# A gated cross-attention block on 8 cores: projections in plain fp32, keys and queries produced transposed

## The chip, the cores and the metric

The kernel runs on one Trainium2 chip with all 8 cores, one sequence of the batch on each core, and no data passes between cores. Every core reads all the weights. The metric is the device time in microseconds (us) of the slowest core, from launch to end. In the text, PE is TensorE (its weight loads, PEld, overlap its products), DVE is VectorE, ACT is ScalarE, POOL is GpSimd and SP is SyncE, which here only issues DMAs.

## The reference, cut to what matters

Per core there are 128 tokens of width 512, and a context of 128 tokens. Attention has 32 query heads and 8 key/value heads (8 groups of four query heads), each of width 128.

```
x = x + tanh(g_xattn) * xattn(layernorm(x), ctx, ctx, mask)
x = x + tanh(g_ffn)   * ffn(layernorm(x))

xattn(query, key, value, mask):
    q = rope(query @ wq)            # wq 512 x 4096, fp32
    k = rope(key @ wk)              # wk 512 x 1024
    v = value @ wv                  # wv 512 x 1024
    w = softmax(where(mask, q k^T / sqrt(128), -1e9))
    return (w v) @ wo               # wo 4096 x 512
ffn(x):                             # 512 -> 1792 -> 512, int4 weights with scales per 128 inputs
    return (silu(x Wg^T) * (x Wu^T)) Wd^T
rope(x) = x * cos + concat(-x2, x1) * sin      # x1, x2: the two halves of a head
```

## The kernel before

The attention part is one loop `for n in range(KV)` over the 8 groups. For each group three pieces of weights of 512 KB come from memory: piece 0 holds keys and values (`KEYS_VALUES`), pieces 1 and 2 hold the queries (`QUERIES`). SP loads them in order (`load_qkv`, L213) and behind those of group g + 1 the two pieces of the output weights of group g (`load_wo`, L220) and one piece of the down weights of the feed-forward part (`load_down`, L224). POOL loads a piece of the gate and up weights (L603) each time that a group's keys and values are done, from group 2 on; their source is int32 and they are cast to bf16 on the way. Each engine works through its own list in the order in which it is written, and waits on semaphores.

A projection is a product in three passes. ACT rounds a piece of weights to fp32r (`weights_hi`, L251), DVE subtracts that from the raw piece (`weights_lo`, L424), and PE multiplies high by high, low by high and high by low (`project`, L653) with the tokens as the stationary operand. `raw_qkv` has 6 slots, that is two groups, and a slot is free when DVE has made `w_lo` from it. The context and the normalised x are split in the same way. The results lie in PSUM with tokens as rows. DVE applies the rotation to them (`times_cos` L470, `times_sin` L476, the sum L535), then PE transposes the five heads (`turn_qk`, L679), and ACT copies them with the scale into `qkT` (`copy_qkT`, L283).

Attention of one group then goes through `score` (PE, L689), `mask_scores` and `row_maximum` (DVE, L497 and L503), `exponentials` (ACT, L313), `invert_sums` (DVE, L508), `normalise_probs` (ACT, L321), `turn_probs` (PE, L697), `copy_probs` (ACT, L290), `attend` (PE, L702), `copy_attended` (ACT, L304) and `output_product` (PE, L720), which adds up over all groups in one bank. In iteration n PE does the projections of group n, the scores of group n - 1 and the probabilities and output product of group n - 2. Between them stand two products that spread scales of the down weights (`spread_scales`, L711), which DVE multiplies into them (`scale_down`, L457). After the loop the last group goes through the same steps in two halves. Then x is normalised again, 72 and 24 products with zeros keep PE busy meanwhile (`keep_clock`, L659), and the feed-forward part runs to the end (L779 to L786).

At the start 64 such products with zeros run while x and the context arrive. The identity (L607), the rotation table (L608), the mask (L609), the two gains (L610, L611) and the scales are loaded from the POOL and ACT queues at once.

Of the kernel before, what the change touches and what calls it, by code (L numbers as in the profile page):

```python
# [39 lines left out]
P = 128  # L40
# [14 lines left out]
QKV_SLOTS, WO_SLOTS = 6, 6  # L55
V_BUFFERS = 3
# [13 lines left out]
def rope_table():  # L70

    inv = (1.0 / np.float32(ROPE_BASE) ** (np.arange(0, DH, 2, dtype=np.float32) / np.float32(DH))).astype(np.float32)
    ang = np.arange(S, dtype=np.float32)[:, None] * inv[None, :]
    cos, sin = np.cos(ang), np.sin(ang)
    return np.concatenate([cos, -sin, sin], axis=1).astype(np.float32)


def split3(hi_a, lo_a, hi_b, lo_b):

    return ((hi_a, hi_b), (hi_a, lo_b), (lo_a, hi_b))  # L80


def build(nc, x_d, ctx_d, mask_d, gx_d, gf_d, wqkv_d, wo_d, gate_up_d, down_d, gate_up_s_d, down_s_d, rope_d, ident_d, out_d):
    with ExitStack() as stack:
# [8 lines left out]
        xT_hi, xT_lo = sb("xT_hi", [P, KT, S], F32R), sb("xT_lo", [P, KT, S], F32R)  # L93
        cT = sb("cT", [P, KT, S])
        cT_hi, cT_lo = sb("cT_hi", [P, KT, S], F32R), sb("cT_lo", [P, KT, S], F32R)
        ident, rope = sb("ident", [P, P]), sb("rope", [P, 3, HALF])
# [5 lines left out]
        raw_qkv, wo_w = sb("raw_qkv", [P, QKV_SLOTS, PIECE]), sb("wo_w", [P, WO_SLOTS, PIECE])  # L102
        w_hi, w_lo = sb("w_hi", [P, 2, QKV_PIECES, PIECE], F32R), sb("w_lo", [P, 2, QKV_PIECES, PIECE], F32R)

        rope_a, rope_b, qkT = sb("rope_a", [P, 2, QKW]), sb("rope_b", [P, QKW]), sb("qkT", [P, QKW])
# [12 lines left out]
        partial = raw_qkv[:, 0:2, :].rearrange("p a (t r k c) -> p a t r k c", t=2, r=2, k=2)  # L118
# [7 lines left out]
        ps_q, ps_kv, ps_k, ps_v = flat[:, 0:QW], flat[:, QW:PW], flat[:, QW:QKW], flat[:, QKW:PW]  # L126
        ps_qkT = flat[:, 2 * 512:2 * 512 + QKW]

        ps_s, ps_pT = (ps[:, 4, :], ps[:, 1, :]), (ps[:, 5, :], ps[:, 0, :])
        ps_oT, ps_last_oT = ps[:, 5, :], (ps[:, 6, :], ps[:, 3, :])  # L130
        ps_scale = ps[:, 6, :]
        ps_y, ps_idle = ps[:, 7, :], ps[:, 4, 0:P]

        ps_xT = ps[:, 0, :].rearrange("p (k t) -> p k t", k=KT)
# [13 lines left out]
        ln_step, zeros_set, eps_set, std_done, x_normed, x_turned, xT_hi_done, xT_lo_done = sem("ln_step"), sem("zeros_set"), sem("eps_set"), sem("std_done"), sem("x_normed"), sem("x_turned"), sem("xT_hi_done"), sem("xT_lo_done")  # L148
        cT_hi_done, cT_lo_done, allow_done, gains_done = sem("cT_hi_done"), sem("cT_lo_done"), sem("allow_done"), sem("gains_done")

        w_lo_done = [sem(f"w_lo_done{piece}") for piece in range(QKV_PIECES)]
        w_hi_done = sem("w_hi_done")
        q_done, kv_done, rotated, roped = sem("q_done"), sem("kv_done"), sem("rotated"), sem("roped")
        qk_turned, qkT_done, v_done = sem("qk_turned"), sem("qkT_done"), sem("v_done")
# [15 lines left out]
        def keys_values_of(w, g, kt):  # L170
            return w[:, g % 2, KEYS_VALUES, kt * 2 * DH:(kt + 1) * 2 * DH]

        def queries_of(w, g, kt):
            return w[:, g % 2, QUERIES[kt // HK], kt % HK * QW:(kt % HK + 1) * QW]
# [11 lines left out]
        def bank_of(banks, heads):  # L186

            return banks[1 if heads[0] else 0][:, columns(heads)]

        def attended_bank(g, heads):  # L190

            if g < KV - 2:
                return ps_oT
            return ps_last_oT[0] if g == KV - 2 else bank_of(ps_last_oT, heads)
# [4 lines left out]

        hi_order = [(0, piece) for piece in range(QKV_PIECES)] + [(1, KEYS_VALUES)]  # L200
# [6 lines left out]
        def _(sp):  # L207
# [19 lines left out]
            for piece in range(QKV_PIECES):  # L227
                load_qkv(0, piece)
# [610 lines left out]
```

## Time and profile before

| | us |
|---|---|
| median of 3 runs | 172.67 (171.81 to 172.72) |
| the profiled execution, its own time | 172.71 |
| its span on the slowest core (core 4) | 170.9 |
| spans of the eight cores | 159.3 to 170.9 |
| loop over the groups, to the end of the last iteration | 123.7 |
| end of the last output product | 136.7 |

| engine | busy, share of the span |
|---|---|
| PE | 137.7 us, 81% |
| DVE | 98.9 us, 58% |
| ACT | 88.3 us, 52% |
| POOL | 17.1 us, 10% |

The span is what the trace covers; the time of the run is 1.8 us longer. A busy share is an average over stages that have different limits, so the chain of waits (which work released which, from the last instruction back to the first) and the slices of the span say more than the totals. In the slices each digit is a fortieth of the span, 4.27 us, in tenths. The clock row is the TensorE clock granted: 9 stands for 2.4 GHz, and 5 for 1.2 GHz.

### The profile page before, as it was taken

Reading aid. Unit: us, or ns where it says so; the run is one execution under the profiler, and the core shown is the slowest. Engines: PE = TensorE matmul, PEld = TensorE weight load, DVE = VectorE, ACT = ScalarE, POOL = GpSimd, SP = SyncE. Lnnn points to the kernel's source line nnn. Section 1 sums busy time; section 2 is a strip of 40 time slices with the busy share of each in tenths; the row PEclk is TensorE's granted clock in tenths of the full one; section 3 lists DMA queues with packets and bytes.
Section 4 is the critical chain, followed back from the end, with each engine's and each line's share of the span. In section 5 each row is a group of like instructions: output and inputs, shape, how many; then the busy total and the mean of one; then the engine's idle time right before and its main releaser. Section 6 shows DMA issues by size and latency. Waiting matters only on the chain.

```text
span 170.9 us, 2380 instructions; the slowest of 8 cores (159.3 to 170.9 us)
## 1 busy us (share of the span) xinstructions
PE 137.7 (81%) x844; PEld 102.1 (60%) x844; DVE 98.9 (58%) x200; ACT 88.3 (52%) x228; POOL 17.1 (10%) x26
## 2 busy tenths in 40 slices
PE   7757528918999980499999139999979999999992
PEld 7755417907758650476875137777544499966640
DVE  2456796938568900847982073843732075999731
ACT  3239508078279104845930394543655446999700
POOL 7330000010001000000100100010000000535200
PEclk9978955895799999569999965999999999999999
DMA  3999999999925999996199997039500000000001
GB/s 104 264 301 275 327 334 360 351 336 250 282 98 126 249 206 317 239 335 250 26 301 190 329 247 261 0 123 267 104 0 0 4 0 4 6 0 0 4 0 61
DMA packets 8483, 29.59 MB, mean 173 GB/s; under 512 B 1068, under 2 KB 1084, under 8 KB 8472
## 3 DMA queue, kind: packets, MB, share of 16 engines
q1 hardware_dynamic: 7056, 25.17, 44.4%
q0 software_dynamic: 1216, 3.96, 14.1%
q10 hardware_dynamic: 200, 0.32, 0.6%
q8 instruction: 7, 0.11, 0.3%
q14 instruction: 4, 0.03, 0.1%
HBM read 32.85 MB, written 0.26 MB: 194 GB/s over the span
## 4 chain that ended last, share of the span: by engine, by line
PE 47%; DMA 33%; ACT 7%; DVE 5%; issue 3%; SPq 2%; POOL 1%; ACTq 0%; DVEq 0%
DMA raw_qkv<-in_wqkv 33%; PE ps L720 12%; PE ps L653 10%; PE ps L786 7%; PE ps L779 3%; ACT probs L313 3%; PE ps L659 3%; PE ps L702 3%; PE ps L689 3%; PE ps L679 2%; PE ps L697 2%; DVE raw_qkv L564 2%; PE ps L711 1%; ACT w_hi L251 1%; DVE w_lo L424 1%
## 5 line engine op out<-in xcount | busy, mean ns | idle before, releaser
L251 ACT ACTIVATE w_hi<-raw_qkv 128x1024 fp32r<-128x1024 f32 x24 | 25.3, 1053 | 37.2 <-DMA raw_qkv<-in_wqkv 37.2
L424 DVE TENSOR_TENSOR w_lo<-raw_qkv,w_hi 128x1024 fp32r<-128x1024 f32 x24 | 29.1, 1216 | 4.7 <-ACT w_hi L251 4.7
L720 PE MATMUL ps<-wo_w,oT 128*128 128x512 f32 x64 | 29.4, 594 | 0.7 <-ACT oT L304 0.7
L697 PE MATMUL ps<-ident,probs 128*128 128x128 f32 x32 | 6.6, 334 | 18.1 <-ACT probs L321 17.8
L720 PEld LDWEIGHTS ps<-wo_w,oT 128*128 128x128 f32 x64 | 11.9, 190 | 12.2 <-issue 10.1
L564 DVE SCALAR_TENSOR_TENSOR raw_qkv<-ps,gate_up_s,raw_qkv 128x128 f32<-128x128 f32 x56 | 15.4, 342 | 3.4 <-ACT raw_qkv L372 3.3
L653 PE MATMUL ps<-w_hi,xT_hi 128*128 128x512 f32 x32 | 16.0, 501 | 1.2 <-DVE xT_lo L436 1.2
L697 PEld LDWEIGHTS ps<-ident,probs 128*128 128x128 f32 x32 | 4.5, 169 | 20.0 <-ACT probs L321 18.4
L372 ACT ACTIVATE raw_qkv<-ps,gate_up_s 128x128 f32<-128x128 f32 x56 | 15.1, 391 | 2.6 <-PE ps L779 2.6
L508 DVE RECIPROCAL inv_sum<-row_sum 128x4 f32<-128x4 f32 (+1 forms) x9 | 1.6, 175 | 25.5 <-ACT probs L313 25.4
L457 DVE TENSOR_TENSOR down_w<-ps,down_w 128x512 f32<-128x512 f32 x14 | 9.6, 687 | 11.1 <-PE ps L711 11.1
L653 PE MATMUL ps<-w_hi,xT_lo 128*128 128x512 f32 x32 | 14.5, 454 | 0.0
L653 PE MATMUL ps<-w_lo,xT_hi 128*128 128x512 f32 x32 | 14.5, 453 | 0.0
L313 ACT ACTIVATE probs<-scores,neg_max 128x128 f32<-128x128 f32 x32 | 12.3, 386 | 3.6 <-DVE neg_max L503 3.6
L653 PE MATMUL ps<-w_hi,cT_hi 128*128 128x256 f32 x32 | 12.0, 376 | 2.4 <-DVE rope_b L476 1.9
L603 POOL DMA_DIRECT2D gate_up_w<-in_gate_up_q x7 | 3.7, 532 | 102.1 <-PE ps L653 102.1
L786 PE MATMUL ps<-down_w,hidden 128*128 128x512 f32 x28 | 12.9, 602 | 0.1
L659 PE MATMUL ps<-zeros 128*128 128x128 bf16 x160 | 12.3, 252 | 1.0 <-DVE zeros L427 1.0
L779 PE MATMUL ps<-fT_hi,gate_up_w 128*128 128x128 f16 x112 | 12.9, 219 | 0.0
L779 PE MATMUL ps<-fT_lo,gate_up_w 128*128 128x128 f16 x112 | 12.9, 219 | 0.0
L659 PEld LDWEIGHTS ps<-zeros 128*128 128x128 bf16 x160 | 11.9, 117 | 1.6 <-DVE zeros L427 1.0
L304 ACT ACTIVATE oT<-ps 128x512 f32<-128x512 f32 (+1 forms) x9 | 4.9, 550 | 13.5 <-PE ps L702 13.5
(75 smaller groups left out, 247.2 us busy)
## 6 DMA issues: line engine op xcount, KB each, us to landing
raw_qkv<-in_wqkv SPq DMA_DIRECT2D x24, 512.0 KB, 14.4
wo_w<-in_wo SPq DMA_DIRECT2D x16, 512.0 KB, 12.3
down_w<-in_down_q SPq DMA_DIRECT2D x7, 512.0 KB, 13.7
gate_up_w<-in_gate_up_q POOLq DMA_DIRECT2D x7, 512.0 KB, 10.0
cT<-in_ctx_t ACTq DMA_DIRECT2D x1, 256.0 KB, 5.7
x<-in_x SPq DMA_DIRECT2D x1, 256.0 KB, 5.5
y_out<-x SPq DMA_DIRECT2D x1, 256.0 KB, 2.0
rope<-in_rope POOLq DMA_DIRECT2D x1, 96.0 KB, 8.2
```

The lines of the kernel that those rows point to most:

```text
L251: nc.scalar.activation(w_hi[:, g % 2, piece, :], raw_qkv[:, i % QKV_SLOTS, :], ACT.Copy).then_inc(w_hi_done, 1)
L313: last = nc.scalar.activation(probs[:, h, :], scores[:, g % 2, h, :], ACT.Exp, bias=neg_max[:, g % 2, h:h + 1], accum_out=row_sum[:, g % 2 ...
L372: last = nc.scalar.activation(partial[:, j % 2, tile, r, k, :], gate_up_bank(j, u)[:, k, :], ACT.Copy, scale=gate_up_s[:, 2 * j + tile, r, ...
L424: nc.vector.tensor_tensor(w_lo[:, g % 2, piece, :], raw_qkv[:, i % QKV_SLOTS, :], w_hi[:, g % 2, piece, :].bitcast(F32), ALU.subtract).the ...
L457: nc.vector.tensor_tensor(down_w[:, t, :], ps_scale, down_w[:, t, :].bitcast(I32), ALU.mult).then_inc(down_scaled, 1)
L564: last = nc.vector.scalar_tensor_tensor(part, gate_up_bank(j, u)[:, 2 + k, :], gate_up_s[:, 2 * j + tile, r, 2 + k:3 + k], part, ALU.mult, ...
L653: last = nc.tensor.matmul(out, lhsT, rhs, start=(kt == 0 and i == 0), stop=(kt == KT - 1 and i == 2))
L659: nc.tensor.matmul(ps_idle, zeros[:], zeros[:], start=True, stop=True)
L697: last = nc.tensor.transpose(out[:, i * S:(i + 1) * S], probs[:, h, :], ident[:])
L720: last = nc.tensor.matmul(ps_y, oT[:, g % 2, h * DH:(h + 1) * DH], output_of(g, h), start=(g == 0 and h == 0), stop=(g == KV - 1 and h == ...
L779: last = nc.tensor.matmul(gate_up_bank(j, u)[:, k, :], gate_up_w[:, 2 * j + tile, r, k, :], part[:, k, :], start=(i == 0), stop=(i == 1))
L786: last = nc.tensor.matmul(ps_ffn, hidden[:, j % 2, tile, :], down_w[:, 2 * j + tile, :], start=(j == 0 and tile == 0), stop=(j == PAIRS - ...
```

## The change

The three-pass products are replaced by plain fp32 products. `weights_hi`, `weights_lo`, the splits of x and context, `turn_qk` and `copy_qkT` go away. The keys and the queries are computed with the weights as the stationary operand and the tokens moving, 128 columns at a time, so they come out already transposed (head width as rows); values stay as they were. The rotation now works on transposed heads: two operations over 64 rows each write the half-swapped product with the sine, one over 128 rows the product with the cosine, and one adds them into `qkT`; the scale rides along. Keys, queries and values have two sets of PSUM banks in turn. `qkv_w` has 9 slots instead of 6, a slot is free when PE has used it, and SP issues the pieces of group g + 2 ahead of the output weights of group g, instead of those of group g + 1. The probabilities and `attend` of group n - 1 stand in iteration n instead of n + 1. The identity comes from the ACT queue right behind the context; mask, gains and the gate scales are issued only when the second query piece of group 0 has landed, and the rows of down scales when x has been transposed. In iteration 1 the queries of group 1 stand ahead of the scores of group 0. The last two scale operations are moved behind the loop.

```diff
-QKV_SLOTS, WO_SLOTS = 6, 6
-V_BUFFERS = 3
+QKV_SLOTS, WO_SLOTS = 9, 6
+V_BUFFERS = 2
+AHEAD = 2
...
-                    sp.wait_ge(w_lo_done[piece], g - QKV_SLOTS // QKV_PIECES + 1)
+                    sp.wait_ge(kv_done if piece == KEYS_VALUES else q_done, g - QKV_SLOTS // QKV_PIECES + 1)
...
+            def rotate(g):
+
+                half_rows = slice(0, HALF), slice(HALF, P)
+                kq, turned = ps_kq[g % 2].rearrange("p (h s) -> p h s", s=S), rope_b[:].rearrange("p (h s) -> p h s", s=S)
+                dve.wait_ge(q_done, g + 1)
                 dve.wait_ge(v_done, g + 1)
...
+                for here, there in (half_rows, half_rows[::-1]):
+                    nc.vector.scalar_tensor_tensor(turned[there], kq[here], QK_SCALE, rope[here, 1, :].unsqueeze(1).broadcast_to((HALF, REP + 1, S)),
+                                                   ALU.mult, ALU.mult).then_inc(rotated, 1)
+                nc.vector.scalar_tensor_tensor(qkT[:].rearrange("p (h s) -> p h s", s=S), kq, QK_SCALE, rope[:, 0, :].unsqueeze(1).broadcast_to((P, REP + 1, S)),
+                                               ALU.mult, ALU.mult).then_inc(rotated, 1)
+                dve.wait_ge(rotated, 3 * (g + 1))
+                nc.vector.tensor_tensor(qkT[:], qkT[:], rope_b[:], ALU.add).then_inc(roped, 1)
...
+            pool.wait_ge(qkv_in[QUERIES[1]], 16)
             pool.dma_start(mask[:], mask_d).then_inc(mask_in, 16)
             pool.dma_start(gains[:, 0:1], gx_d.partition_broadcast(P)).then_inc(gains_in, 16)
...
+                for kt in range(KT):
+                    nc.tensor.matmul(ps_kq[g % 2][:, 0:DH], keys_values_of(g, kt, 0), cT[:, kt, :], start=(kt == 0), stop=(kt == KT - 1))
+                for kt in range(KT):
+                    last = nc.tensor.matmul(ps_v[g % 2], cT[:, kt, :], keys_values_of(g, kt, 1), start=(kt == 0), stop=(kt == KT - 1))
+                last.then_inc(kv_done, 1)
+
+            def queries(g):
+                for piece in QUERIES:
+                    i = g * QKV_PIECES + piece
+                    pe.wait_ge(qkv_in[i % QKV_SLOTS], 16 * (i // QKV_SLOTS + 1))
+                for h in range(REP):
+                    for kt in range(KT):
+                        last = nc.tensor.matmul(ps_kq[g % 2][:, (h + 1) * S:(h + 2) * S], queries_of(g, h, kt), xT[:, kt, :], start=(kt == 0), stop=(kt == KT - 1))
+                last.then_inc(q_done, 1)
```

Three places of the program show what moved. The first is SP's list, its loads from the down weights of group 1 on, before. `w_lo_done0` to `w_lo_done2` say that DVE has made the low part of piece 0 to 2, and `y_done` that an output product is complete.

```order
L224 DMA down_w<-in_down_q 128x1024
L213 DMA raw_qkv<-in_wqkv 128x1024 [waits w_lo_done0]
L213 DMA raw_qkv<-in_wqkv 128x1024 [waits w_lo_done1]
L213 DMA raw_qkv<-in_wqkv 128x1024 [waits w_lo_done2]
L220 DMA wo_w<-in_wo 128x1024 x2
L224 DMA down_w<-in_down_q 128x1024
L213 DMA raw_qkv<-in_wqkv 128x1024 [waits w_lo_done0]
L213 DMA raw_qkv<-in_wqkv 128x1024 [waits w_lo_done1]
L213 DMA raw_qkv<-in_wqkv 128x1024 [waits w_lo_done2]
L220 DMA wo_w<-in_wo 128x1024 [waits y_done] x2
```

The same place of SP's list in the changed kernel, from the start on; `kv_done` and `q_done` say that PE has finished the keys and values, or the queries, of a group.

```order
L209 DMA x<-in_x 128x512
L196 DMA qkv_w<-in_wqkv 128x1024 x9
L203 DMA wo_w<-in_wo 128x1024 x2
L207 DMA down_w<-in_down_q 128x1024
L196 DMA qkv_w<-in_wqkv 128x1024 [waits kv_done]
L196 DMA qkv_w<-in_wqkv 128x1024 [waits q_done] x2
L203 DMA wo_w<-in_wo 128x1024 x2
L207 DMA down_w<-in_down_q 128x1024
```

Nine pieces are issued without a wait where six were, and the first output weights, which need no wait in either kernel, stand behind three groups of projections instead of two.

The second place is ACT's list in iteration 2, before, from the last rounding of a piece in iteration 1 on (L251); `qkv_in` is the arrival of a piece.

```order
L251 ACTIVATE w_hi<-raw_qkv 128x1024 [waits kv_done,qkv_in3]
L313 ACTIVATE probs,row_sum<-scores,neg_max 128x128 [waits max_done]
L313 ACTIVATE probs,row_sum<-scores,neg_max 128x128 x3
L321 ACTIVATE probs<-probs,inv_sum 128x128 [waits inv_done]
L321 ACTIVATE probs<-probs,inv_sum 128x128 x3
L251 ACTIVATE w_hi<-raw_qkv 128x1024 [waits q_done,qkv_in4]
```

The same place in the changed kernel.

```order
L262 ACTIVATE v<-ps 128x128 [waits kv_done]
L278 ACTIVATE probs,row_sum<-scores,neg_max 128x128 [waits max_done]
L278 ACTIVATE probs,row_sum<-scores,neg_max 128x128 x3
L286 ACTIVATE probs<-probs,inv_sum 128x128 [waits inv_done]
L286 ACTIVATE probs<-probs,inv_sum 128x128 x3
L255 ACTIVATE pT<-ps 128x512 [waits p_turned]
```

No instruction of ACT waits for a piece of weights any more, and the copy of the probabilities of a group follows their exponentials directly.

The third place is PE's list in iteration 2, before, from the probabilities of group 0 on.

```order
L697 MATMUL ps<-ident,probs 128x128 x4
L679 MATMUL ps<-ident,rope_a 128x128 x5
L653 MATMUL ps<-w_hi,xT_hi 128x512
L653 MATMUL ps<-w_lo,xT_hi 128x512
L653 MATMUL ps<-w_hi,xT_lo 128x512
L653 MATMUL ps<-w_hi,xT_hi 128x512
L653 MATMUL ps<-w_lo,xT_hi 128x512
L653 MATMUL ps<-w_hi,xT_lo 128x512
L711 MATMUL ps<-s_parts,row_of 128x512
L702 MATMUL ps<-pT,v 128x512
L689 MATMUL ps<-qkT 128x128 x4
```

PE's list in the changed kernel, from the end of iteration 1 (the probabilities and `attend` of group 0) through iteration 2.

```order
L612 MATMUL ps<-ident,probs 128x128 x4
L617 MATMUL ps<-pT,v 128x512
L580 MATMUL ps<-cT,qkv_w 128x128 x4
L582 MATMUL ps<-qkv_w,cT 128x128 x4
L601 MATMUL ps<-qkT 128x128 x4
L626 MATMUL ps<-s_parts,row_of 128x512
L591 MATMUL ps<-xT,qkv_w 128x128 x16
L626 MATMUL ps<-s_parts,row_of 128x512
L635 MATMUL ps<-wo_w,oT 128x512 x3
L612 MATMUL ps<-ident,probs 128x128 x4
L635 MATMUL ps<-wo_w,oT 128x512
L617 MATMUL ps<-pT,v 128x512
```

The transposes of the heads are gone, the probabilities of a group come one iteration earlier and stand behind three of the four output products, and all projections are of 128 columns.

## Rows read from the trace of the kernel before

**Rows 1.** The page, first line and chain that ended last, by line.
```profile
span 170.9 us, 2380 instructions; the slowest of 8 cores (159.3 to 170.9 us)
...
DMA raw_qkv<-in_wqkv 33%; PE ps L720 12%; PE ps L653 10%; PE ps L786 7%; PE ps L779 3%; ACT probs L313 3%; PE ps L659 3%; PE ps L702 3%; PE ps L689 3%; PE ps L679 2%; PE ps L697 2%; DVE raw_qkv L564 2%; PE ps L711 1%; ACT w_hi L251 1%; DVE w_lo L424 1%
```

**Rows 2.** The page, 40 slices: PE busy, granted clock, DMA busy, GB/s.
```profile
PE   7757528918999980499999139999979999999992
...
PEclk9978955895799999569999965999999999999999
DMA  3999999999925999996199997039500000000001
GB/s 104 264 301 275 327 334 360 351 336 250 282 98 126 249 206 317 239 335 250 26 301 190 329 247 261 0 123 267 104 0 0 4 0 4 6 0 0 4 0 61
```

**Rows 3.** Chain of waits in time, the stretches of DMA: start us, us, what.
```profile
18.73 16.28 DMA raw_qkv<-in_wqkv
...
64.49 14.35 DMA raw_qkv<-in_wqkv
...
83.70 12.98 DMA raw_qkv<-in_wqkv
```

**Rows 4.** SP's timeline: start us, us, operation, tile, count.
```profile
28.23 4.53 SPq L213 DMA_DIRECT2D raw_qkv<-in_wqkv  x3
51.34 0.80 SPq L220 DMA_DIRECT2D wo_w<-in_wo  x2
...
64.49 2.07 SPq L213 DMA_DIRECT2D raw_qkv<-in_wqkv  x3
```

**Rows 5.** Chain of waits, iteration 7, which waits for nothing.
```profile
112.87 1.43 PE ps L653 x12
114.30 0.44 PE ps L697 x4
114.74 0.55 PE ps L679 x5
115.28 1.40 PE ps L653 x6
116.68 0.23 PE ps L711
116.91 0.86 PE ps L702 x2
117.77 0.89 PE ps L689 x8
...
120.29 3.43 PE ps L720 x8
```

**Rows 6.** Chain of waits, scores and probabilities of the last group, first idle products.
```profile
125.06 1.16 PE ps L689 x8
...
129.19 0.44 PE ps L697 x2
...
136.72 4.02 PE ps L659 x72
```

**Rows 7.** Groups of instructions: busy us, mean ns of one; idle before.
```profile
L313 ACT ACTIVATE probs<-scores,neg_max 128x128 f32<-128x128 f32 x32 | 12.3, 386 | 3.6 <-DVE neg_max L503 3.6
L689 PEld LDWEIGHTS ps<-qkT 128*128 128x128 f32 x64 | 8.7, 199 | 3.7 <-issue 2.9 <-ACT qkT L283 0.6
L497 DVE COPY_PREDICATED scores<-allowed,ps 128x512 f32<-128x512 uint8 x7 | 5.1, 731 | 1.0 <-PE ps L689 1.0
L535 DVE TENSOR_TENSOR rope_a<-rope_a,rope_b 128x640 f32<-128x640 f32 x8 | 6.4, 798 | 0.0
L549 DVE SCALAR_TENSOR_TENSOR x<-ps,gains,x 128x512 f32<-128x512 f32 x1 | 0.7, 749 | 6.9 <-PE ps L720 6.9
```

**Rows 8.** ACT's timeline, the second piece of group 1 (first query piece).
```profile
18.10 1.06 ACT L251 ACTIVATE w_hi<-raw_qkv 128x1024 fp32r<-128x1024 f32 x1 [0.72 <-DMA raw_qkv<-in_wqkv]
```

**Rows 9.** The page, DMA issues: KB each, us from issue to landing.
```profile
mask<-in_mask POOLq DMA_DIRECT2D x1, 64.0 KB, 8.7
```

More of the change, by code:

```diff
@@ L168, in build, with keys_values_of, queries_of @@
         ALL_HEADS, HALVES = range(REP), (range(HK), range(HK, REP))
[L170 to L174, printed above, removed]
+        def keys_values_of(g, kt, which):
+            first = kt * 2 * DH + which * DH
+            return qkv_w[:, g * QKV_PIECES % QKV_SLOTS, first:first + DH]
+        def queries_of(g, h, kt):
+            first = kt % HK * QW + h * DH
+            return qkv_w[:, (g * QKV_PIECES + QUERIES[kt // HK]) % QKV_SLOTS, first:first + DH]
         def output_of(g, h):
@@ L184, in count, with bank_of @@
             return g + 1 + (1 if heads[0] else 0)
[L186 to L194, printed above, removed]
+        def bank_of(bank, last_banks, g, heads):
+            if g < KV - 1:
+                return bank[:, columns(heads)]
+            return last_banks[1 if heads[0] else 0][:, columns(heads)]
         def gate_up_bank(j, u):
             return ps_gate_up[(4 * j + u) % len(ps_gate_up)]
-        hi_order = [(0, piece) for piece in range(QKV_PIECES)] + [(1, KEYS_VALUES)]
-        for n in range(KV - 1):
-            hi_order += [(n + 1, piece) for piece in QUERIES] + ([(n + 2, KEYS_VALUES)] if n + 2 < KV else [])
         block = stack.enter_context(nc.Block())
@@ L289, in copy_probs @@
                     act.wait_ge(o_done, g)
-                nc.scalar.activation(pT[:, columns(heads)], bank_of(ps_pT, heads), ACT.Copy).then_inc(pT_done, 1)
+                nc.scalar.activation(pT[:, columns(heads)], bank_of(ps_pT, ps_last_pT, g, heads), ACT.Copy).then_inc(pT_done, 1)
             def copy_values(g):
@@ L303, in copy_attended @@
                     act.wait_ge(y_done, g - 1)
[L304 removed]
+                nc.scalar.activation(oT[:, g % 2, columns(heads)], bank_of(ps_oT, ps_last_oT, g, heads), ACT.Copy).then_inc(oT_done, 1)
             def exponentials(g, heads=ALL_HEADS):
@@ L640, in turn_tokens @@
                 last.then_inc(done, 1)
-            def project(out, hi, lo, weights, g, tiles=range(KT)):
-                if weights is queries_of and tiles[0] == 0 and g >= 1:
-                    pe.wait_ge(rotated, 2 * g)
-                for kt in tiles:
-                    if weights is queries_of and kt % HK == 0:
-                        pe.wait_ge(w_lo_done[QUERIES[kt // HK]], g + 1)
-                    passes = split3(hi[:, kt, :], lo[:, kt, :], weights(w_hi, g, kt), weights(w_lo, g, kt))
-                    for i, (lhsT, rhs) in enumerate(passes):
-                        last = nc.tensor.matmul(out, lhsT, rhs, start=(kt == 0 and i == 0), stop=(kt == KT - 1 and i == 2))
-                return last
             def keep_clock(products):
@@ L684, in score @@
+            def score(g, heads=ALL_HEADS):
+                pe.wait_ge(roped, g + 1)
                 if g >= 1:
                     pe.wait_ge(masked, g)
-                out = bank_of(ps_s, heads)
+                out = bank_of(ps_s, ps_last_s, g, heads)
                 for i, h in enumerate(heads):
-                    last = nc.tensor.matmul(out[:, i * S:(i + 1) * S], qkT[:, h * DH:(h + 1) * DH], qkT[:, QW:QKW], start=True, stop=True)
+                    last = nc.tensor.matmul(out[:, i * S:(i + 1) * S], qkT[:, (h + 1) * S:(h + 2) * S], qkT[:, 0:S], start=True, stop=True)
```

236 lines of the change are left out of this document (79 added, 157 removed).

## The prediction, made before the changed kernel was run

> **What bounds the kernel now.** I read the chain of waits first. A third of it is one thing, the loads of the projection weights [rows 1]. In order of time these are stretches of 13 to 16 us, which end at 35.0, 78.8 and 96.7 us [rows 3]. The slices show what lies around them [rows 2]: PE falls to 1, 0 and 1 tenths in slices 8, 15 and 22 (34, 64 and 94 us), and the slice or two after each has a granted clock of 5 or 6 tenths, the 1.2 GHz level, though PE is full again. So each shortage is paid twice, once as idle time and once as slow products. Yet the DMA engines aren't full throughout: they drop to 2 and 5 tenths in slices 11 and 12, to 6 and 1 in 18 and 19, to 0 in slice 25. Weights come late because they are asked for late. SP had issued the pieces of group 4 from 28.2 us on, then stood at the output weights of group 3, which wait for an output product, until 51.3 us, and group 6 followed only at 64.5 us [rows 4]. ACT makes it worse. It works in order, and in its list the rounding of the next group's piece stands ahead of the exponentials of the previous one, so a late piece stops the softmax too.
>
> An iteration that waits for nothing shows the other limit. From 112.87 us PE goes without a gap through 1.43 + 0.44 + 0.55 + 1.40 + 0.23 + 0.86 + 0.89, then 1.40 and 0.23 again, and 3.43 us, 10.9 us in all [rows 5]. Eight of them are 87 us, while the loop ends at 123.7 us.
>
> **PE's work per group.** A plain fp32 product is recorded as two passes. The scores are four products of 128 columns, eight passes, in 0.89 us, so 0.111 us for a pass, with a new weight load for each [rows 5]. Keys and values are 8 such products and the queries 16. That is 48 passes, 5.34 us (1.78 and 3.56). They replace 1.43 + 2 x 1.40 + 0.55 = 4.78 us of split products and transposes, so PE gets 0.56 us more per group. An iteration is then 5.34 + 0.89 + 2 x 0.23 + 0.44 + 0.86 + 3.43 = 11.4 us at the full clock. The cost is certain and small; PE has nothing to hide it.
>
> **DVE and ACT.** The 24 roundings and 24 differences of weights vanish, with the splits of x and context, the copies of transposed heads and POOL's one. None of that time is itself a gain, since both engines have room; what counts is that no engine but PE waits for weights. DVE's new rotation is three operations of 640 columns and an add. The nearest rows are 0.75 us for such an operation of 512 columns from PSUM and 0.80 us for an add of 640 [rows 7]. I take 0.9 three times and 0.8, 3.5 us; the two on 64 rows can hardly cost less, since the columns are as many, and the trace has no operation that moves between the halves of the rows, so for the set I keep 2.4 to 5 us. Counted from the start of an iteration, the queries end at 1.78 + 0.89 + 0.23 + 3.56 = 6.5 us and the rotation at 10.0. The scores that need it stand at 11.4 + 1.8 = 13.2 us. It has 3.2 us to spare, so even the upper bound stays hidden.
>
> The softmax of a group is now wanted in the same iteration. Scores end at 2.7 us; masking 0.73 us, a maximum as long, four exponentials of 0.39 us and four normalisations about as long [rows 7], with the reciprocal 4.7 us, done at 7.4 us. PE wants it after 1.78 + 0.89 + 0.23 + 3.56 + 0.23 and three output products (2.57), at 9.3 us. Two microseconds to spare. The 0.6 us copy behind the transposes is covered by the fourth output product of 0.86 us.
>
> **Loads.** With 9 slots, freed by PE, piece by piece, the request for group n + 3 is made in iteration n, and output weights for group n + 1 at its end. Each has two iterations, some 23 us, against the 13 to 16 us that a load took in the crowd. So requests are never short, and what is left is the rate. Up to 29.9 us the slices hold 1965 x 4.27 = 8.4 MB [rows 2]; the start of the loads is hardly changed. There remain 29.6 - 8.4 - 0.3 (the result) = 20.9 MB. What rate full engines give once gate and up weights are in the mix, the slices with 9 tenths of DMA show: 13 to 17 and 20 to 23, on average 268 GB/s. At that 20.9 MB take 78.0 us, to 107.9 us, and I add 2 us for the last to land, 109.9.
>
> The Trainium skill (DMA: Bandwidth & Descriptors, Specifications) gives about 358 GB/s as a core's limit at the memory. The best slice, 360, agrees. By that estimate 20.9 MB would take 58 us and loads would bound nothing. The sum goes by the mean of the slices.
>
> **The start.** The first query piece of group 1 has landed at 18.1 us [rows 8], the second follows 512 KB or 1.6 us later, at 19.7. Moving mask, gains and scales behind takes 0.2 MB out of the way, 0.6 us. So the queries of group 1 run from 19.1 to 22.7 us, the scores of group 0 to 23.6. But the mask is now asked for when the queries of group 0 have landed, about two pieces before 18.1, less the 0.6: 14 us. It took 8.7 us [rows 9]; the comparison and the scale splits behind it on DVE take about 2 us, so masking can start at 24.6. That is a new wait of 1 us. It makes the softmax end at 29.3, and transposes, copy and attend (0.44 + 0.6 + 0.86) bring iteration 2 to 31 us. PE has then been idle for 5.7 us, and as after every such gap the next 4 us run at 1.2 GHz, which costs 2 us. Bounds for this stretch: 28 us, no slow clock, if the mask needs 4 us on its own; 34 us if it lands late.
>
> **The sum.** Iterations 2 to 7: 31 + 2 + 6 x 11.4 = 101.4 us. The last group: the first transposes start 4.1 us after its scores [rows 6], and three output products (2.57 us) hide in that. Then 0.22 + 0.86 + 0.22 + 0.23 + 0.86 + 0.23 + 3.43 = 6.05 us, end at 111.6 us. The last loads arrive at 109.9, and the last two output products (1.7 us) follow them: 111.6 as well. Two limits that meet hinder each other a little, so I take 112.5 us. The rest is not changed: from the end of the last output product, 136.7 us [rows 6], to the end of the span, 170.9, 34.2 us. Span 146.7 us, and with the 1.8 us around it 148.5 us. The profiled execution took 172.71 us, as good as the median of 172.67, so no correction.
>
> **The rivals.**
> A. As above, PE and loads level, 145 to 152 us. For it: demand is 3.67 MB per 11.4 us, 321 GB/s, which early slices (327 to 360) show and later ones don't.
> B. The loads bound the loop, since eight cores now ask for weights all the time, with int32 sources among them. The low pair of slices, 13 and 14 (249, 206), has 228 GB/s. 20.9 MB then take 92 us, to 122 us, plus 2 and 1.7, 125.3 us, which gives 161.3 us; at 247 GB/s, 154 us. So 152 to 161 us.
> C. Everything at its better bound: iteration 2 starts at 28 us at full clock, loads at 317 GB/s, the mean of slices 2 to 9, in no one's way. 28 + 68.4 + 10.2 = 106.6, so 142.6 us.
> D. Slower than before: weight loads aren't hidden in a long run of 128-column passes. One load lasts 199 ns by its own row [rows 7], and it is hidden in the trace for 8 in a row; the change has 32 in a row. If each pass took 0.199 us, a group would need 48 x 0.088 = 4.2 us more, all on PE, 34 us over eight, 182 us. It decides from 0.174 us per pass on (24.2 us / 384). Against it: the eight passes of the scores showed no sign of slowing.
> The Trainium skill (TensorE: Matmul & The Clock Gate, LDWEIGHTS) lets a load take its columns at 1.2 GHz, an estimated 107 ns for 128. By that rule it stays hidden under a pass of 111 ns, and D is void.
> E. The change doesn't do what it says: SP still stands at the output weights while projections are wanted. The order of its list speaks against that, as those come behind.
>
> **How the numbers follow.** A 0.60, B 0.22, C 0.11, D 0.04, E and the rest 0.03 (near 165 us). The predicted time is A's, 148.5 us. A range of 142 to 159 us holds C's, A's and most of B, somewhat over eight in ten. A difference under 0.5% can't be told from none here. Faster takes in A, B, C and E, 0.95; slower is D, 0.04; 0.01 lies between.
>
> **What would show it.** Right: no DMA stretch beyond about 25 us in the chain except near the last output weights; PE at 9 tenths and clock 9 from slice 8 or 9 of the new span to the end of the loop; iterations of 11.4 us; rows of 128-column passes 0.111 us apart; one gap of some 5 us before the first transposed probabilities. Wrong: passes more than 0.12 us apart (D), DMA full with PE waiting for qkv_w or wo_w in the middle (B), PE waiting for qkT or probs in each iteration, which would mean that the rotation or softmax estimate fell, or a mask that lands well before 20 us (C).

## The result and the profile after

| | before | changed |
|---|---|---|
| median | 172.69 us of 4 (171.81 to 173.91) | 159.91 us of 4 (149.56 to 170.49) |
| ratio, undisturbed runs | 1 | 0.869, 95% interval 0.858 to 0.879 |
| profiled execution | 172.71 us | 150.59 us |
| its span, slowest core | 170.9 us | 148.8 us |
| spans of the eight cores | 159.3 to 170.9 us | 144.6 to 148.8 us |

In some runs of the changed kernel two or four cores had a granted clock near 0.82 and took 167 to 169 us while the others took 145 to 148 us, so the ratio compares the undisturbed runs (149.56 and 150.59 us), and further on, in a series where cores 0 to 3 had the lower clock in every run of the variants, only cores 4 to 7 are compared.

The page of the changed kernel: PE, its clock, DMA and GB/s in 40 slices of 3.72 us, the head of the chain, and the delay of the loads at the end.

```profile
span 148.8 us, 2598 instructions; the slowest of 8 cores (144.6 to 148.8 us)
...
PE   7964997089999999999999999999999999999991
...
PEclk9998799655999999999999999999999999999999
DMA  5998979999999999999999999899000000000001
GB/s 154 231 292 316 327 241 345 329 336 351 349 235 296 339 258 236 323 269 213 381 287 225 344 304 216 293 215 161 17 0 0 4 0 7 0 0 7 0 0 70
...
PE 81%; DMA 7%; DVE 4%; ACT 3%; issue 1%; POOL 1%; SPq 1%; ACTq 0%; DVEq 0%
...
qkv_w<-in_wqkv SPq DMA_DIRECT2D x24, 512.0 KB, 18.1
```

Beside [rows 1] and [rows 2]: the loads' share of the chain fell from 33% to 7%, and PE has one hole, in slice 7, where there were three. Its clock falls to 5 tenths once, in slices 8 and 9 behind the hole, and more briefly in slices 3 and 4. DMA is full to slice 27, 104 us, with no gap in it.

The same kernel, chain of waits in order of time: start us, us, what. First the start.

```profile
13.30 5.44 PE ps L591 x32
...
20.53 3.57 PE ps L591 x32
24.10 0.91 PE ps L601 x8
...
28.40 1.29 ACT probs L286 x4
29.73 1.13 PE ps L612 x4
30.88 0.61 ACT pT L255
31.53 2.07 PE ps L617 x2
33.60 1.71 PE ps L580 x8
...
37.02 1.17 PE ps L601 x8
```

Then an iteration of the loop, which stands beside [rows 5], and the last group, beside [rows 6].

```profile
58.60 0.89 PE ps L580 x8
...
61.52 3.57 PE ps L591 x32
...
69.19 0.95 PE ps L617 x2
70.15 0.89 PE ps L580 x8
...
104.79 0.89 PE ps L601 x8
...
111.20 3.43 PE ps L635 x8
114.64 4.02 PE ps L565 x72
```

L580 and L582 are keys and values, L591 queries, L601 scores, L626 the spread scales, L612 the transposed probabilities, L617 `attend`, L635 the output product, L565 the products with zeros. An iteration is 11.55 us of PE and nothing else (70.15 - 58.60).

The waits of the same core that bear on the start: us in total, times, longest.

```profile
DVE scores L429 <- PE ps L601: 27.7, 8, 6.4
...
PE ps L612 <- ACT probs L286: 4.7, 1, 4.7
...
PE ps L591 <- DMA qkv_w<-in_wqkv: 3.4, 1, 3.4
```

PE waits twice in the whole attention part for something that matters: 3.4 us for a query piece of group 0 and 4.7 us for the first softmax. From iteration 2 on there is no gap. The first line says what masking waits for, summed over the groups: the scores, not the mask.

### The profile page after: what moved, and what is told of

It reads as the page before. It is cut to its first block, busy times and chain, and to the rows that moved or that the text cites. A ratio compares the mean times of both kernels' runs of the same rounds, so it can differ in the third digit from the quotient of the medians.

```text
span 148.8 us, 2598 instructions; the slowest of 8 cores (144.6 to 148.8 us)
## 1 busy us (share of the span) xinstructions
PE 135.6 (91%) x996; PEld 105.3 (71%) x996; DVE 76.8 (52%) x167; ACT 59.8 (40%) x195; POOL 15.4 (10%) x24
## 4 chain that ended last, share of the span: by engine, by line
PE 81%; DMA 7%; DVE 4%; ACT 3%; issue 1%; POOL 1%; SPq 1%; ACTq 0%; DVEq 0%
PE ps L591 20%; PE ps L635 19%; PE ps L702 8%; DMA qkv_w<-in_wqkv 7%; PE ps L617 6%; PE ps L601 5%; PE ps L582 5%; PE ps L580 5%; PE ps L695 4%; PE ps L565 4%; PE ps L612 3%; PE ps L626 2%; DVE qkv_w L485 2%; ACT probs L278 1%; POOL gate_up L548 1%
## 5 line engine op out<-in xcount | busy, mean ns | idle before, releaser
L591 PE MATMUL ps<-xT,qkv_w 128*128 128x128 f32 x256 | 31.6, 284 | 3.4 <-DMA qkv_w<-in_wqkv 3.4
L591 PEld LDWEIGHTS ps<-xT,qkv_w 128*128 128x128 f32 x256 | 31.3, 201 | 3.9 <-issue 3.6
L635 PE MATMUL ps<-wo_w,oT 128*128 128x512 f32 x64 | 30.0, 593 | 0.0
L416 DVE SCALAR_TENSOR_TENSOR rope_b<-ps,rope 64x640 f32<-64x640 f32 x16 | 13.1, 822 | 15.5 <-PE ps L591 15.2
L429 DVE COPY_PREDICATED scores<-allowed,ps 128x512 f32<-128x512 uint8 (+1 forms) x9 | 6.0, 666 | 27.7 <-PE ps L601 27.7
L635 PEld LDWEIGHTS ps<-wo_w,oT 128*128 128x128 f32 x64 | 11.5, 190 | 8.4 <-issue 8.1
L485 DVE SCALAR_TENSOR_TENSOR qkv_w<-ps,gate_up_s,qkv_w 128x128 f32<-128x128 f32 x56 | 15.4, 341 | 3.4 <-ACT qkv_w L324 3.3
L324 ACT ACTIVATE qkv_w<-ps,gate_up_s 128x128 f32<-128x128 f32 x56 | 15.1, 392 | 2.6 <-PE ps L695 2.6
L565 PE MATMUL ps<-zeros 128*128 128x128 bf16 x160 | 12.2, 251 | 1.0 <-DVE zeros L372 1.0
L565 PEld LDWEIGHTS ps<-zeros 128*128 128x128 bf16 x160 | 11.8, 116 | 1.6 <-DVE zeros L372 1.0
L695 PEld LDWEIGHTS ps<-fT_lo,gate_up_w 128*128 128x128 bf16 x112 | 11.0, 98 | 1.0 <-issue 1.0
L580 PEld LDWEIGHTS ps<-cT,qkv_w 128*128 128x128 f32 x64 | 9.1, 209 | 3.6 <-issue 3.4
L695 PEld LDWEIGHTS ps<-fT_hi,gate_up_w 128*128 128x128 bf16 x112 | 11.0, 98 | 0.7 <-issue 0.7
L548 POOL TENSOR_TENSOR gate_up<-qkv_w 128x512 f32<-128x512 f32 x6 | 7.6, 1273 | 34.3 <-DVE qkv_w L485 34.3
L612 PEld LDWEIGHTS ps<-ident,probs 128*128 128x128 f32 x32 | 4.3, 150 | 9.1 <-ACT probs L286 4.9
## 6 DMA issues: line engine op xcount, KB each, us to landing
qkv_w<-in_wqkv SPq DMA_DIRECT2D x24, 512.0 KB, 18.1
```

What stands on the lines that cost most here:

```text
L324: last = nc.scalar.activation(partial[:, j % 2, tile, r, k, :], gate_up_bank(j, u)[:, k, :], ACT.Copy, scale=gate_up_s[:, 2 * j + tile, r, ...
L416: nc.vector.scalar_tensor_tensor(turned[there], kq[here], QK_SCALE, rope[here, 1, :].unsqueeze(1).broadcast_to((HALF, REP + 1, S)), ALU.mu ...
L485: last = nc.vector.scalar_tensor_tensor(part, gate_up_bank(j, u)[:, 2 + k, :], gate_up_s[:, 2 * j + tile, r, 2 + k:3 + k], part, ALU.mult, ...
L548: nc.gpsimd.tensor_tensor(gate_up[:, j % 2, :, :, :], partial[:, j % 2, :, :, 0, :], partial[:, j % 2, :, :, 1, :], ALU.add).then_inc(gu_s ...
L565: nc.tensor.matmul(ps_idle, zeros[:], zeros[:], start=True, stop=True)
L580: nc.tensor.matmul(ps_kq[g % 2][:, 0:DH], keys_values_of(g, kt, 0), cT[:, kt, :], start=(kt == 0), stop=(kt == KT - 1))
```

## The experiments

My theory after the result: the time came from the loads, which were late because SP asked late, and in the changed kernel 9 slots and the new order of SP's list cure that. The rival: what cured it is that ACT and DVE no longer want the weights early and in order, and SP's order is of no account. A second pair is about what bounds the changed kernel, and a third about its start.

### Is it the order of SP's list, the slots, or ACT's list?

Four kernels shared their runs of the kernel before (173.37 us, median of 7). **Only SP's order**, in the kernel before, still 6 slots:

```diff
-            for piece in range(QKV_PIECES):
-                load_qkv(0, piece)
+            for g in range(2):
+                for piece in range(QKV_PIECES):
+                    load_qkv(g, piece)
             for g in range(KV):
-                if g + 1 < KV:
+                if g + 2 < KV:
                     for piece in range(QKV_PIECES):
-                        load_qkv(g + 1, piece)
+                        load_qkv(g + 2, piece)
```

> The kernel before with 6 slots as it had, only SP's order changed: the pieces of group g + 2 ahead of the output weights of group g. Theory 1, SP's stand at the output weights is the cause of the late requests: nearly the whole gain of the run with 9 slots, 10 us or more. Rival, the number of slots is the cause: under 3 us.

Measured: 156.5 us (156.23 to 159.34), ratio 0.902 (0.898 to 0.906). **The same with 9 slots:**

```diff
-QKV_SLOTS, WO_SLOTS = 6, 6
+QKV_SLOTS, WO_SLOTS = 9, 6
```

> The kernel before with only its loads changed: 9 slots instead of 6, and the pieces of group g + 2 issued ahead of the output weights of group g. The three-pass products and all other orders stay. Theory 1, weights came late because they were asked for late: the stretches of DMA in the chain after 35 us vanish, PE idles no more at 64 and 94 us, and most of the gain (15 to 20 us) appears here, a span near 150 to 155 us. Rival, the plain fp32 products are what matters, since they take the roundings off ACT and DVE: 5 us or less.

Measured: 156.61 us (155.73 to 158.85), ratio 0.904 (0.897 to 0.910). The order alone, a change of a few lines, does ten of the thirteen per cent, and 9 slots add nothing that this can show. The kernel with the order alone, PE in slices, and its waits:

```profile
PE   7854440995999999999998939999799999999991
```
```profile
ACT w_hi L252 <- DMA raw_qkv<-in_wqkv: 12.6, 9, 3.3
...
PE ps L698 <- ACT probs L322: 2.9, 3, 1.8
```

In the kernel before, on its slowest core, the same two waits are:

```profile
ACT w_hi L251 <- DMA raw_qkv<-in_wqkv: 37.2, 11, 9.5
...
PE ps L697 <- ACT probs L321: 17.8, 3, 7.0
```

ACT waits a third of what it did, and PE's wait for probabilities is nearly gone. **The other way round,** the kernel before with SP's list as it was, and ACT's rounding of a first piece, in iteration n that of group n + 2, behind the softmax:

```diff
-                if n + 2 < KV:
-                    weights_hi(n + 2, KEYS_VALUES)
                 if n >= 1:
                     exponentials(n - 1)
                     normalise_probs(n - 1)
+                if n + 2 < KV:
+                    weights_hi(n + 2, KEYS_VALUES)
```

> The kernel before with one edit on ACT: the rounding of the next group's keys and values stands behind the exponentials and the normalisation of the group before, not ahead of them. Loads and slots as before. With SP's order alone the kernel before went to 0.90 of its time, and the changed kernel keeps its gain with the old loads, so a request was late only for somebody who wanted it early. Theory 1, that somebody is ACT in front of the softmax: this edit alone also takes most of the stalls away, 10 us or more. Theory 2, any use of the weights on ACT an iteration ahead of PE is enough, wherever it stands, since PE needs the differences for its next group too: under 5 us.

This one and the three of the last group ran in a later series, on another chip than the kernels above. Measured: 164.88 us (median of 6, 164.12 to 173.69) against 175.32 for the kernel before in this series. Of cores 4 to 7 the slowest span is 158.9 us on the mean of the runs, against 170.6, so 11.7 us less. On the same four cores of its own series SP's order takes off 16.3 us (170.6 to 154.3). So ACT's place alone gives about seven tenths of what SP's order gave, and the first theory's 10 us or more came. The waits on core 5 show what is left:

```profile
ACT w_hi L251 <- DMA raw_qkv<-in_wqkv: 17.7, 14, 5.7
DVE w_lo L424 <- ACT w_hi L251: 16.1, 8, 4.8
```

On core 5 of the kernel before they were 33.8 and 5.2 us, and PE's wait for probabilities 13.4 us. The softmax is free now, but the weights are still late, and DVE waits for them instead. So both causes that the prediction named are real. The two gains make 28 us, more than the 23 us that the whole change takes off these cores, so they overlap.

**The changed kernel with the old slots and order:**

```diff
-QKV_SLOTS, WO_SLOTS = 9, 6
+QKV_SLOTS, WO_SLOTS = 6, 6
-AHEAD = 2
+AHEAD = 1
```

> The changed kernel with its loads as before: 6 slots and the pieces of group g + 1 ahead of the output weights of group g. A slot is now free only when PE has used it, so a request for group n + 2 is made in iteration n behind the output weights, 11 to 13 us ahead of its use, while loads take 13 to 18 us. Theory 1 (late requests): DMA stretches come back into the chain, PE idles each second iteration and its clock falls, span 158 to 170 us. Rival (plain fp32 is the gain): the span stays under 152 us.

Measured: 152.45 us (152.12 to 153.04), ratio 0.881 (0.877 to 0.884). My theory, which wanted 158 us or more, falls here. Its page:

```profile
PE   7967993289999999999999999999999999999991
...
PEclk9997898555998888999999999999999999999998
DMA  4999789999999999999999999799300000000001
...
qkv_w<-in_wqkv SPq DMA_DIRECT2D x24, 512.0 KB, 10.5
```

PE has no hole in the loop and the DMA engines are as full. A piece lands 10.5 us after its issue instead of 18.1, so the three more slots only make pieces stand longer in the queue. SP still stands at output weights here, 23.8 us in all, but it asks for a piece two iterations ahead of its use. First SP's timeline, the pieces of group 5, then the chain, the keys and values of group 5:

```profile
48.80 6.40 SPq L196 DMA_DIRECT2D qkv_w<-in_wqkv  x3
```
```profile
71.84 0.89 PE ps L580 x8
```

That is 23 us of time for a landing of 10.5 us, where my expectation had 11 to 13 us. PE wants a piece only when its iteration comes. Before, ACT wanted the first piece of group n + 2 in iteration n already, with the softmax behind it. That this is why the old order costs nothing here is read from the lists and fits the edit on ACT, but no run isolates it, as the changed kernel differs in more than this. Compared on one chip, plain fp32 with the old order is 4 us shorter than splits with the new one (152.45 and 156.5 us). That the slots are worth nothing at all is not settled, since the changed kernel was not run in that series; the intervals of 0.869 (0.858 to 0.879) and 0.881 (0.877 to 0.884) allow 0 to 2.5%, and in the series below the changed kernel itself stands at 0.889 (154.05 and 173.29 us).

### Do PE and the loads really lie level?

**Half of the queries' contraction.** The queries take 2 of 4 contraction tiles, so a part of the computation is left out, while all weights are still loaded.

```diff
-                    for kt in range(KT):
-                        last = nc.tensor.matmul(ps_kq[g % 2][:, (h + 1) * S:(h + 2) * S], queries_of(g, h, kt), xT[:, kt, :], start=(kt == 0), stop=(kt == KT - 1))
+                    for kt in range(0, KT, 2):
+                        last = nc.tensor.matmul(ps_kq[g % 2][:, (h + 1) * S:(h + 2) * S], queries_of(g, h, kt), xT[:, kt, :], start=(kt == 0), stop=(kt == 2))
```

> The changed kernel with only two of the four contraction tiles of the queries: that part of the computation is left out, 16 of PE's passes per group, 1.8 us of 11.5. Everything is still loaded. If PE bounds the loop with loads well ahead, it ends 13 to 14 us earlier, near a span of 135 us. If loads and PE are level, as predicted (last output weights at 109.9 us), it ends at most 2 to 3 us earlier, since PE then waits for loads. In between, the last load tells how much slack there was.

Measured: 146.52 us (145.77 to 147.43), ratio 0.846 (0.841 to 0.851). PE has 16 passes less per group, 8 x 16 x 0.1115 = 14.3 us. The last output product ends at 110.96 us instead of 116.32 in the six-slot kernel on the same chip, 5.4 us less. The rest went into waits for loads. PE in its slices, and a piece of its chain:

```profile
PE   7866780699999999994899999199999999999990
```
```profile
71.98 21.65 DMA down_w<-in_down_q
```

A DMA stretch of 21.65 us is back in the chain (it ends at a piece of the down weights, which DVE scales and PE then waits for), and PE has holes in slices 18 and 25 (slices of 3.63 us). So the loads allow an end of the attention part at about 111 us, and PE alone needs 114.6 us in the changed kernel and 116.3 us in the six-slot one. The near tie of the prediction is real, with PE the later by 4 to 5 us.

### What does the start cost?

Four kernels on one chip, with 173.29 us (median of 7) for the kernel before. **The changed kernel again:**

> The changed kernel again, as the one that the next three are compared with on the same chip. By both theories the slowest core's span is 146 to 149 us, iterations 3 to 7 take 11.5 us each, and cores differ by where the 1.2 GHz clock lasts at the start.

Measured: 154.05 us (153.3 to 154.99, of 6), span 151.5 us, where 146 to 149 us were expected. **The scores of group 0 ahead of the queries of group 1,** that is, this part of the change undone:

```diff
-                queries(n)
                 if n == 1:
                     score(0)
+                queries(n)
```

> The scores of group 0 are put back ahead of the queries of group 1. Theory 1, that what PE does between the scores and the first transposed probabilities decides: the softmax of group 0 now has 3.6 us of queries over it, the gap of 4.7 us before the first transposes shrinks to 2 us, the clock stays at 2.4 GHz, and the loop ends 3 to 4 us earlier. Theory 2, that the mask and the scale splits on DVE decide (they end at 24.05 us in the trace after): the softmax can begin only 1 us earlier, so the gain is 1 us or less. Rival of both: PE stands 1.7 us for the rotation of group 0 ahead of the scores, and nothing is gained.

Measured: 151.68 us (150.62 to 152.33, of 6), 2.4 us less, and the two ranges do not meet. The mean span over all runs falls from 151.1 to 148.1 us on cores 0 to 3 and from 148.5 to 144.7 on cores 4 to 7. The wait for the first softmax, changed kernel again and then this one:

```profile
PE ps L612 <- ACT probs L286: 4.8, 1, 4.8
```
```profile
PE ps L612 <- ACT probs L286: 1.8, 1, 1.8
```

The queries of group 1 now run while the softmax of group 0 does. Part of the gain is paid back elsewhere. First a line of PE's timeline of this version (start us, us, operation, idle before), then two of DVE's:

```profile
20.88 1.16 PE L601 MATMUL ps<-qkT 128*128 128x128 f32 x8 [1.75 <-DVE qkT L421]
```
```profile
20.00 0.83 DVE L421 TENSOR_TENSOR qkT<-qkT,rope_b 128x640 f32<-128x640 f32 x1
...
22.68 0.73 DVE L429 COPY_PREDICATED scores<-allowed,ps 128x512 f32<-128x512 uint8 x1
```

PE stands 1.75 us for the rotation, and between the rotation and masking DVE makes `allowed` and the parts of the scale rows, so masking starts at 22.68 us where it started at 24.20 in the changed kernel on this chip. Behind early scores the next limit is DVE's list, not the mask's arrival. So each theory had one part: the gap shrinks to 1.8 us as the first said, while the softmax comes only 1.5 us sooner, near the 1 us of the second.

**The clock held through both gaps,** by products with zeros while PE waits for the query pieces of group 0 and for the first softmax:

```diff
+                    keep_clock(48)
                     pe.wait_ge(xT_done, 1)
...
+                if n == 1:
+                    keep_clock(72, ps_scale[:, 0:P])
                 if n >= 1:
                     turn_probs(n - 1)
```

> Nothing of the work moves; 48 products with zeros are put ahead of the queries of group 0 (they take 2.7 us at full clock) and 72 behind the scores of group 0 (4.0 us), both in stretches where PE idles. Theory 1, that idle time lowers the clock and the low clock costs 1.9 us in the queries of group 0 and 3.1 us from the attend product to the scores of group 1: the loop ends 3 to 5 us earlier and the cores lie closer together. Theory 2, that the slow stretches are hidden by waits for loads or for DVE: under 1 us.

Measured: 152.46 us (151.91 to 152.6, of 4), 1.6 us less than the changed kernel there, about half of the 3 to 5 us expected. **Both,** the scores first and the clock held, with fewer products behind the scores:

```diff
-                    keep_clock(72, ps_scale[:, 0:P])
+                    keep_clock(24, ps_scale[:, 0:P])
```

> Scores of group 0 ahead of the queries of group 1, and 48 and 24 products with zeros in the two gaps. If both effects are real and add up, the loop ends 5 to 6 us earlier than in the changed kernel, a span near 142 to 143 us. If the clock is the whole of it, this is no better than the products with zeros alone.

Measured: 150.69 us (149.81 to 150.87, of 6), against 154.05, 2.2% less, and no run of the one reaches the other. The 5 to 6 us expected came on cores 4 to 7 (mean span 148.5 and 143.1 us) and not on cores 0 to 3 (151.1 and 148.0), where it is no more than the scores alone gave. Against the scores alone it is 1.0 us less and the ranges overlap, so what the zeros add there is not settled. The chain of the changed kernel on this chip, then of this one, from the normalised probabilities to the queries of group 2:

```profile
27.58 1.29 ACT probs L286 x4
...
30.71 2.07 PE ps L617 x2
...
36.12 3.57 PE ps L591 x32
```
```profile
25.65 1.29 ACT probs L286 x4
...
28.33 1.12 PE ps L617 x2
...
32.36 3.57 PE ps L591 x32
```

1.9 us come from the earlier softmax, and 1.8 more from the steps behind it, which run at 2.4 GHz. The last output product ends at 113.88 instead of 117.33 us; of the 3.8 us gained at the start 3.45 are left at the end, as expected where PE bounds the loop.

**Small transfers at once,** in the later series, beside the changed kernel and the version with both edits: the wait in front of the mask, gains and gate scales is taken out.

```diff
-            pool.wait_ge(qkv_in[QUERIES[1]], 16)
             pool.dma_start(mask[:], mask_d).then_inc(mask_in, 16)
```

> The changed kernel with mask, gains and gate scales issued at the start, as before. By the trace after, masking of group 0 starts when the scores end (25.03 us) and not when the mask lands (by 21 us), so nothing waits for it. Theory 1: holding them back only takes 0.2 MB from in front of the weights; the second query piece of group 0 lands 0.5 to 1 us later here and the span is 0.5 to 1 us longer. Rival, their more than a thousand small packets cost the engines much more than their bytes: 2 us or more longer. Rival on the other side: the mask is early, and it is faster.

> The changed kernel on the same chip as the two beside it, to compare them with. Both theories: 0.87 to 0.89 of the time of the kernel before.

> The version with the scores of group 0 first and zeros in both gaps, once more, on another chip or at another time: if its gain on the changed kernel is real it is again 2 per cent, 3 us, and the span of each core is shorter by about as much.

Measured, cores 4 to 7: 147.1, 147.1, 147.8, 149.7 us with the small transfers at once; 145.0, 146.3, 145.7, 146.2 us for the changed kernel; 143.4, 142.8, 142.6, 143.7 us for the version with scores first and kept clock. (The medians over all cores are 165.8, 162.95 and 159.75 us. One run with the transfers at once took 352.44 us, every core 277 us or more at full clock; what it met is not known, and it is left out of the means.) So putting them later saves 2.1 us on the mean of the four cores here, and 1.8 us over all runs (148.0 and 146.3 us), where 0.5 to 1 us was expected. The chain on core 4, the queries of group 0, with the transfers at once and then with them late:

```profile
13.07 5.44 PE ps L590 x32
```
```profile
12.13 3.81 PE ps L591 x32
```

With the transfers late the queries start 0.9 us sooner and take 3.81 us instead of 5.44. PE had waited 2.02 us in front of them in both, so the length of the wait did not decide this. On cores 5, 6 and 7 they start 0.3 us sooner, 0.25 us later and 1.9 us sooner, and take 5.44 us with the transfers at once and 3.81 us without, as on core 4. The transfers have 121 KB, an estimated 0.4 us at 282 GB/s; most of the rest is the clock. That clock is not tied to them alone. In the five profiled executions with late transfers and no zeros here (the changed kernel three times, six slots, scores first) 6 of 40 cores did these queries in 5.44 us, after waits of 1.9 to 3.4 us, while others kept 3.81 us after waits of up to 2.5 us; with the transfers at once it was 6 of 8 cores. Why more of them is not shown. The best version is 2.7 us (1.8%) shorter on these cores than the changed kernel here too, so it beats both kernels in two series.

## Why the prediction was right, and where not

Predicted 148.5 us (142 to 159), measured 150.6 us in the profiled execution, with a span of 148.8 us against 146.7. The direction and the likeliest case (A, PE and loads nearly level) held, the mechanism in part, and the closeness of the number owes something to luck, as the sum below shows. By the prediction's own steps:

**What bounds the kernel.** That weights were late because they were asked for late, and that ACT's place in the chain made it worse, is shown by the two single edits: 0.902 for SP's order, about seven tenths of that gain for ACT's. The piece that ACT rounds ahead of the exponentials is that of group n + 2 in iteration n, one group further ahead than the prediction has it.

**PE's work per group.** 48 passes, 0.111 us each, 11.4 us an iteration; measured 11.55 us, with the 32 passes of the queries in 3.57 us, 0.1116 us apart. The small difference is `attend`, 0.95 us for 0.86, and the spread scales. Five iterations give 0.7 us more than predicted. D is ruled out: no pass is slower in a run of 32.

The groups of the weight loads of the queries and of the rotation on 64 rows, page of the changed kernel: busy us and mean ns, idle before.

```profile
L591 PEld LDWEIGHTS ps<-xT,qkv_w 128*128 128x128 f32 x256 | 31.3, 201 | 3.9 <-issue 3.6
L416 DVE SCALAR_TENSOR_TENSOR rope_b<-ps,rope 64x640 f32<-64x640 f32 x16 | 13.1, 822 | 15.5 <-PE ps L591 15.2
```

A load has a row of 201 ns and stays hidden. The rule of the Trainium skill (TensorE: Matmul & The Clock Gate, LDWEIGHTS), an estimated 107 ns for 128 columns, had made D void. The passes 0.1116 us apart are what it leads to, but the row of a load is 201 ns and not 107, so the rows bear out the hiding and not the duration.

**DVE and ACT.** The rotation of 64 rows took 0.82 us, where I took 0.9, and is hidden in every iteration; so is the softmax in iterations 2 to 7. The softmax chain of group 0, from masking to the last normalisation, took 4.66 us (25.03 to 29.69), predicted 4.7.

**Loads.** The step that gave 9 slots and the new order the credit failed in part. They make requests early, as said, but the six-slot kernel shows that the changed kernel did not need it. The rate was slightly better than the 268 GB/s I took: slices 8 to 27 hold 20.9 MB in 74.4 us, 282 GB/s. The Trainium skill (DMA: Bandwidth & Descriptors, Specifications) gives 358 GB/s as a core's limit, and one slice here shows 381, so no estimate should take 358 as the ceiling of a short stretch; the mean, cast loads among it, stays far below either, and it is what the sum needs. The 0.9 us for two limits that hinder each other, a term with no row behind it, was not paid: the last group goes through without a wait.

**The start.** This is the step that failed. It had the mask land at 22.7 us and masking wait for it, and for DVE's work behind it, until 24.6 us, 1 us behind the scores. There was no such wait. DVE's timeline on the slowest core:

```profile
22.14 0.22 DVE L453 TENSOR_SCALAR allowed<-mask 128x128 uint8<-128x128 f32 x1
...
25.03 0.72 DVE L429 COPY_PREDICATED scores<-allowed,ps 128x512 f32<-128x512 uint8 x1 [0.98 <-PE ps L601]
```

The mask was in place when DVE had finished the rotation, and DVE then waited for the scores; on all eight cores it was the scores that released masking. They were late here, at 25.0 us instead of 23.6, because PE had stood for 3.4 us in front of the queries of group 0 and did them at 1.2 GHz, 5.44 us for 3.57. That is so on this core and core 1; on the other six these queries took 3.81 us and the scores ended at 21.7 to 23.0 us. On the slowest core the two misses nearly cancel, which is luck, and the softmax ended at 29.7 us, predicted 29.3.

The miss behind it did not cancel. I let the slow clock begin with iteration 2 and last 4 us. It began with the first transposes, 29.73 us, so these and `attend` took 1.13 and 2.07 us for 0.44 and 0.95, and lasted to the scores at 37 us. Transposes, copy and `attend` brought iteration 2 to 33.6 us instead of 31, 3.9 us (3.4 to 3.9 on the eight cores) where the prediction adds 1.7 (its three terms make 1.9, so 0.2 us is a slip in its sum). Inside iteration 2 the slow clock cost 0.82 + 0.82 + 0.28 = 1.9 us, as the sum had it (2).

**The sum.** 0.4 us (softmax) and 2.2 us (slow steps ahead of iteration 2) at the start, 0.7 us in iterations 3 to 7, less 0.35 us in the last group (9.85 for 10.2), less 0.9 us for the tie: 2.1 us, which is 148.8 less 146.7. So 3.3 us were missing, and 1.25 us too much elsewhere hid a part of them. Behind the output product 34.16 us, predicted 34.2.

**The rivals.** B did not come: from iteration 2 on PE never waits for loads. C's 28 us for the start of iteration 2 did not come even with both edits (28.7 to 29.9 us over the cores). E: SP does stand at output weights, 29.2 us in all in the changed kernel and 23.8 us in the six-slot one, and PE waits for none of these loads in either.

## What to carry to other kernels

When loads come late, look at who wants them first and what is queued behind him: a piece wanted iterations early by an in-order engine, with the softmax behind it, costs nearly as much as a piece asked for late (11.7 and 16.3 us here), and either cure alone takes much of the time back. Try the cheap cure first; a few lines of order gave 10% here, and the rewrite, with old slots and order, 2.4% more on the same chip (152.45 and 156.5 us, ratios 0.881 and 0.902). Count a gap of PE with the slow steps behind it, from the first instruction after the gap, not from the next landmark of the loop.

## What the runs showed of the hardware that I had not expected

- In dense loops the granted clock stands at 8 tenths in some slices, neither of the two levels that I had counted with. The six-slot kernel shows it in slices 12 to 15. In the version with both edits cores 0 to 3 had a mean clock of 0.96, spans of 147.1 to 148.0 us and queries of up to 4.27 us for 32 passes; cores 4 to 7 had 1.00 and 142.7 to 144.2 us, all in one run. The same changed kernel, 150.6 us in one series and 154.05 in another, fits this: in the second its granted clock has many slices at 8. The Trainium skill (TensorE: Matmul & The Clock Gate, Seeing it yourself) knows a limit that takes all cores of a die to 13/16 of the clock in dense work on many cores. The rows are near it: 3.57 us for 32 passes at full clock, 4.27 us at 8 tenths, a ratio of 0.84. The 0.82 of the result, though, met two or four cores and not whole dies. What decides which cores it meets stays open; no run tried it.
- After a wait of 2.02 us on core 4 the 32 passes of the queries took 5.44 us in one kernel and 3.81 us in another, so the length of PE's wait alone did not tell whether its clock fell. A few small transfers, 121 KB in all, went with the slow case on 6 of 8 cores.
- An operation of DVE that reads one half of the rows and writes the other costs 0.82 us for 640 columns of 64 rows, the same as one of 128 rows (0.824 us).
